# Adapter diagonals of set 0 laid from w0 plus ones, in place of transposes of x, in a float32 gated MLP with per-sequence adapters

### What is the reference?

```python
w = weights[idx]                              # 32 x 32 for each sequence
x = x + einsum('bct,bcd->bdt', x, w)          # x1, layer 0
def lora(x, W, A, B):                         # rank 16, A and B by the sequence's adapter
    return x @ W + (x @ A[idx]) @ B[idx]
gate, up = lora(x, Wg, Ag, Bg), lora(x, Wu, Au, Bu)   # 256 -> 1024
x = x + lora(silu(gate) * up, Wd, Ad, Bd)             # 1024 -> 256
```

### What was edited?

`ident_c`, 128x32 with a one where the column is the partition modulo 32, is now made directly by a memset and four selects, and the 128x128 `ident` is gone. VectorE and GpSimd each add `ident_c` to half of w0 (`add_ones`), and all diagonals are copied from `w0_one`, once both halves are done. The four transposing steps `turn_x` are gone, the four `l0` run one behind the other, `spread_idx` runs behind them, and the first run of warm-up calls is 7 long and not 8.

```diff
-    WARM, WARM_MORE = 8, 1
+    WARM, WARM_MORE = 7, 1
@@ diagonal
             if g < 2:
                 eng.wait_ge(zero_ready, 1)
-                eng.wait_ge(w0_in, 16)
+                eng.wait_ge(w0_one_ready, 2)
             elif g >= GU:
-                eng.wait_ge(w0_one_ready, 1)
                 eng.wait_ge(x1T_done, g - GU + 1)
-            whole = w0_rep if g < GU else w0_one
...
+        def add_ones(eng, half_n):
+
+            ns = slice(half_n * N // 2, (half_n + 1) * N // 2)
+            eng.wait_ge(ident_c_ready, SG)
+            eng.wait_ge(w0_in, 16)
+            eng.tensor_tensor(w0_one[:, ns], w0_rep[:, ns], ident_c[:].unsqueeze(1).to_broadcast([P, N // 2, C]), ALU.add
+                              ).then_inc(w0_one_ready, 1)
@@ gpsimd
-            pool.memset(ident[:], 0.0).then_inc(ident_step, 1)
-            pool.wait_ge(ident_step, 1)
-            pool.affine_select(out=ident[:], in_=ident[:], compare_op=ALU.not_equal, fill=1.0, base=0,
-                               pattern=[[-1, P]], channel_multiplier=1).then_inc(ident_ready, 1)
+            pool.memset(ident_c[:], 0.0).then_inc(ident_step, 1)
+            for s in range(SG):
+                pool.wait_ge(ident_step, s + 1)
+                ones = pool.affine_select(out=ident_c[:], in_=ident_c[:], compare_op=ALU.not_equal, fill=1.0,
+                                          base=-s * C, pattern=[[-1, C]], channel_multiplier=1)
+                ones.then_inc(ident_c_ready if s == SG - 1 else ident_step, SG if s == SG - 1 else 1)
             pool.memset(w0_diag[:], 0.0).then_inc(zero_ready, 1)
             pool.wait_ge(idx_in, 16)
             first = [adapters(ENG.Pool, g) for g in POOL_DIAG[:2]]
-            pool.wait_ge(ident_ready, 1)
+            add_ones(pool, 1)
             for g, ns in zip(POOL_DIAG[:2], first):
                 diagonal(pool, g, ns)
-            for s in range(SG):
-                last = pool.tensor_copy(ident_c[s * C:(s + 1) * C], ident[s * C:(s + 1) * C, s * C:(s + 1) * C])
-            last.then_inc(ident_c_ready, 1)
-            pool.wait_ge(ident_c_ready, 1)
-            pool.tensor_tensor(w0_one[:], w0_rep[:], ident_c[:].unsqueeze(1).to_broadcast([P, N, C]), ALU.add
-                               ).then_inc(w0_one_ready, 1)
@@ tensor
-            def turn_x(g):
...
-                if g >= GU:
-                    pe.wait_ge(x_in[3], 16)
+                pe.wait_ge(x_in[(0, 1, 2, 2)[g] if g < GU else 3], 16)
...
             warm(WARM)
-            turn_x(0)
-            l0(0)
+            for g in range(GU):
+                l0(g)
             spread_idx()
-            turn_x(1)
-            l0(1)
-            turn_x(2)
-            l0(2)
-            turn_x(3)
-            l0(3)
             warm(WARM_MORE)
@@ vector
             first = [adapters(ENG.DVE, g) for g in DVE_DIAG]
+            add_ones(dve, 0)
```

More of the change, by code:

```diff
@@ L73, in cond_resid_kernel @@
         act_warm = sb("act_warm", [P, 1])
-        ident = sb("ident", [P, P])
         pe_warm = sb("pe_warm", [P, P])
@@ L133, in cond_resid_kernel @@
         ident_step = sem("ident_step")
-        ident_ready = sem("ident_ready")
         row_ready = sem("row_ready")
@@ L348, in diagonal @@
                 last = eng.tensor_copy(w0_diag[at, g % GU, at],
-                                       whole[at, bass.ds(n, 1), :].rearrange("p a c -> p (a c)"))
+                                       w0_one[at, bass.ds(n, 1), :].rearrange("p a c -> p (a c)"))
             last.then_inc(diag_ready[0 if g in DVE_DIAG else 1], 1)
+        def add_ones(eng, half_n):
[4 more added lines that the diff above has]
+                              ).then_inc(w0_one_ready, 1)
         @block.gpsimd
@@ L576, in l0 @@
                 for k in range(K):
-                    mm = pe.matmul(ps[:, k], x_by_k[:, k], w0_diag[:, g % GU], start=(g >= GU and k == 0), stop=True,
+                    mm = pe.matmul(ps[:, k], x_by_k[:, k], w0_diag[:, g % GU], start=(k == 0), stop=(k == K - 1),
                                    skip_group_check=True)
```

### Where does the old version spend its time?

How to read it: one execution, slowest core, us unless ns; L and a number is a source line. 1 busy time by engine, 2 the same in 40 slices (tenths; PEclk the granted TensorE clock), 3 DMA queues, 4 the chain that set the end, 5 groups by cost and what they waited for, 6 DMA issues and landing times.

```text
span 115.8 us, 2000 instructions
## 1 busy us (share of the span) xinstructions
PE 111.9 (97%) x601; PEld 99.2 (86%) x601; DVE 63.4 (55%) x147; ACT 49.8 (43%) x106; POOL 24.0 (21%) x77
## 2 busy tenths in 40 slices
PE   6999999999999999999999999999999999999990
PEld 6999888888888889999989888888888889999980
DVE  3657964867687776468594534433242243425531
ACT  4076666635768553236434163422432242333220
POOL 4788000062000040432631107000000000020240
PEclk9999999999999999999999999999999999999997
DMA  3999996894223443002316334100000000001102
GB/s 77 332 287 268 260 241 97 209 304 155 56 60 68 112 123 90 0 0 67 74 33 172 68 89 125 58 0 0 0 6 0 0 0 0 0 0 45 48 6 91
DMA packets 17932, 10.48 MB, mean 91 GB/s; under 512 B 9986, under 2 KB 17282, under 8 KB 17922
## 3 DMA queue, kind: packets, MB, share of 16 engines
q1 hardware_dynamic: 17634, 10.10, 33.9%
q10 hardware_dynamic: 288, 0.26, 0.8%
HBM read 8.26 MB, written 2.10 MB: 89 GB/s over the span
## 4 chain that ended last, share of the span: by engine, by line
PE 58%; issue 33%; POOL 3%; DVE 2%; POOLq 1%; ACT 1%; DVEq 0%
PE y_ps L690 4%; PE y_ps L692 4%; PE y_ps L691 4%; PE gate_ps L636 4%; PE gate_ps L638 4%; PE up_ps L638 4%; PE gate_ps L642 4%; PE up_ps L636 4%; PE up_ps L642 4%; PE gate_ps L546 3%; POOL out_sb L392 3%; PE gate_ps L577 2%; PE up_ps L653 1%; PE up_ps L651 1%; PE gate_ps L653 1%
## 5 line engine op out<-in xcount | busy, mean ns | idle before, releaser
L872 DVE TENSOR_TENSOR sg<-up_ps,sg 128x512 f32<-128x512 f32 x16 | 11.1, 692 | 25.6 <-PE up_ps L653 21.7
L470 ACT ACTIVATE hT_hi<-sg 128x512 fp32r<-128x512 f32 x16 | 10.1, 631 | 22.8 <-DVE sg L872 22.8
L690 PE MATMUL y_ps<-wdx,hT_hi 128*128 128x320 f32 (+1 forms) x64 | 19.8, 309 | 0.0
L691 PE MATMUL y_ps<-wdx,hT_hi 128*128 128x320 f32 (+1 forms) x64 | 19.7, 307 | 0.0
L692 PE MATMUL y_ps<-wdx,hT_lo 128*128 128x320 f32 (+1 forms) x64 | 19.7, 308 | 0.0
L382 POOL COPY ad_grp<-ad_raw 128x128 f32 x32 | 9.6, 341 | 44.8 <-DVE wdx L858 32.4
L464 ACT ACTIVATE sg<-gate_ps 128x512 f32<-128x512 f32 x16 | 9.6, 598 | 10.1 <-PE gate_ps L653 7.8
L876 DVE TENSOR_TENSOR hT_lo<-sg,hT_hi 128x512 fp32r<-128x512 f32 x16 | 11.0, 690 | 4.9 <-ACT hT_hi L470 4.9
L392 POOL TENSOR_TENSOR out_sb<-out_sb,x_tok 128x256 f32<-128x256 f32 x7 | 5.2, 739 | 41.0 <-ACT out_sb L482 41.0
L691 PEld LDWEIGHTS y_ps<-wdx,hT_hi 128*128 128x128 f32 x64 | 12.0, 188 | 0.1
L690 PEld LDWEIGHTS y_ps<-wdx,hT_hi 128*128 128x128 f32 x64 | 12.0, 188 | 0.1
(11 more groups left out here) (141 smaller groups left out, 209.9 us busy)
## 6 DMA issues: line engine op xcount, KB each, us to landing
w_raw<-in_Wg SPq DMA_DIRECT2D x4, 256.0 KB, 5.0
w_raw<-in_Wu SPq DMA_DIRECT2D x4, 256.0 KB, 5.5
b_raw<-in_B_all SPq DMA_DIRECT2D x8, 128.0 KB, 5.0
w_raw<-in_Wd SPq DMA_DIRECT2D x2, 512.0 KB, 6.1
bd_raw<-in_B_all SPq DMA_DIRECT2D x32, 32.0 KB, 1.8
out_dram<-x_blk SPq DMA_DIRECT2D x32, 32.0 KB, 1.6
x_tok<-out_dram SPq DMA_DIRECT2D x8, 128.0 KB, 2.3
out_dram<-out_sb SPq DMA_DIRECT2D x8, 128.0 KB, 1.7
```

The costliest lines, as they stand in the source:

```text
L470: act.activation(hT_hi[:, j % KK], sg[:, j % 2], ACT.Copy).then_inc(hT_hi_ready, 1)
L690: pe.matmul(ps, hT_hi[:, t, group(g)], hi, start=(start and t == ts[0]), stop=False, skip_group_check=True)
L691: pe.matmul(ps, hT_hi[:, t, group(g)], lo, start=False, stop=False, skip_group_check=True)
L872: dve.tensor_tensor(sg[:, j % 2], up_ps[j % 2][:], sg[:, j % 2], ALU.mult).then_inc(h_ready, 1)
```

### How long did it take before?

| | before |
|---|---|
| median of 3 runs | 117.94 us (117.38 to 117.96) |
| the profiled execution's own time | 117.6 us |
| its span in the profile | 115.8 us |
| mean granted clock of TensorE | 0.994 |
| TensorE busy | 111.9 us, 97% of the span |
| VectorE busy | 63.4 us, 55% |
| ScalarE busy | 49.8 us, 43% |
| GpSimd busy | 24.0 us, 21% |

### What did the forecast say?

TensorE was taken to bound the front; removing two groups' transposes (0.43 us each) and one warm-up (0.47 us), against some 0.4 us idle, gave 0.9 us, nearly all reaching the end: 117.0 us, range 116.3 to 117.9 us.

### Did it help?

Run time went down by 0.56%.

The changed kernel took 117.26 us (median of 20 executions, 116.64 to 120.66), the kernel before 117.82 us in the same comparison (20 executions, 117.13 to 118.48). The ratio is 0.9944 with a 95% interval of 0.9923 to 0.9964: a small gain, 0.66 us by the ratio and 0.56 us by the medians. Three of the 20 executions took 118.4 to 120.7 us and are not in the ratio.

What follows compares the result with a forecast made beforehand.

Steps and rivals of the forecast that it cites:

- The likeliest outcome: Whole kernel: faster by over 0.5%, chance 0.68, against 0.21 for within 0.5% and 0.11 for slower.
- The start of the first product: Front: GpSimd's add ends near 3.75 us, first diagonal at about 4.75 us, TensorE idles some 0.4 us, loads at 4.8 us.
- The step that failed: Front, group 1's product: finished near 6.1 us against 7.0 us now, a gain of 0.9 us.
- The transposes of two groups: TensorE's front: removing the transposes takes away 0.43 us for each of the first two groups.
- The warm-up call: TensorE's start: one of eight warm-ups taken away, 0.47 us, so the warm-up would end at 4.38 us.
- The index product and the second warm-up call: Behind the products: the index product and remaining warm-up come while ScalarE rounds A, and cost nothing.
- Nearly all reaches the end: After the front: PE has no wait long enough to absorb the 0.9 us gain, so nearly all reaches the end.
- The way to the other side: Before the first product: new idle lowers the clock for ranks and first tiles, about 119.0 us; slower had chance 0.11.

### Why was the prediction right in direction and too large in size?

**The forecast and the time.** The prediction had 117.0 us, 0.9 us below the 117.94 us of three runs. The changed kernel took 117.26 us, and the gain was 0.56 us by the medians and 0.66 us by the ratio. The kernel before took 117.82 us in that comparison, 0.12 us less than in the three runs, and this luck brought the time nearer to the forecast. The likeliest outcome, faster by over 0.5%, came by a narrow margin: 0.56%, with an interval from 0.36% to 0.77%.

**The main cause.** In the kernel before, TensorE worked without a gap from 1 us on. ScalarE rounds x1 of groups 0 and 1 and then A, the adapters' matrices that the ranks are computed with; so the end of group 1's product set when it could go on to A, and with it what follows. The change leaves the start of the first useful matmul where it was (4.83 us, when the first block is ready, against 4.85 us in the chain of before) and takes two things out of the stretch between it and the end of group 1's product: the transposes of groups 0 and 1, which were two matmul instructions each, and the index product, which moved behind group 3. Group 1's product so ended at 6.28 us and not 6.97 us, A's rounding began at 6.60 us and not 7.29 us, and the last addition, the last instruction of the span, began at 112.47 us and not 113.20 us. The gain is made before 7 us and is carried to the end.

**What it is worth at the same clock.** TensorE's clock rose to its high level at 5.16 us in one profile of the kernel before and at 6.26 us in another, and the last addition moved by 0.49 us with it, from 113.20 to 113.69 us. In two profiles of the changed kernel it rose at 5.39 and 6.59 us, and the last addition moved by 0.55 us. So about half the delay of the rise is lost. Brought to a rise at 5.39 us by that half, the kernel before has its last addition at 113.32 and 113.26 us, and the changed one at 112.47 and 112.42 us: an estimated 0.84 us apart.

The parts add up to nearly that. At the high clock a transpose pair behind other matmuls takes 0.23 us in the chain (group 2 in the kernel before), two pairs 0.46 us. The index product takes 0.33 us, and the pair behind it took 0.43 us, 0.20 us more than such a pair elsewhere: together 0.53 us. Against this stands the start on an idle engine: with the clock low throughout, the first eight products took 2.08 us, 0.37 us more than twice the 0.85 us of the next four; with the clock high throughout they took 1.10 us from the start of the first, 0.15 us more than eight steps of 0.118 us. With about 0.2 us for it, an estimate between these two, 0.8 us is left.

The median moved by 0.56 us and the ratio by 0.66 us. That the rise comes before 4.83 us in some executions, where the changed kernel only waits and gains nothing from it while the kernel before gains half of it, would explain the rest. The fastest executions of the two kernels, 117.13 and 116.64 us, lie 0.49 us apart, which fits. No profile of the unaltered changed kernel with so early a rise was taken, so that is argued and not shown.

**The start of the first product.** The prediction had GpSimd's add from 3.3 to 3.75 us, 0.4 us of idle TensorE and a start at 4.8 us. It was 3.34 to 3.80 us, 0.41 us and 4.83 us. Two errors cancel within this: the copies began 0.21 us behind the add and not at once, and four of them took 0.79 us and not 0.96 us.

**The step that failed** is the size at the front: group 1 was to finish near 6.1 us against 7.0 us, a gain of 0.9 us. It was 6.28 and 6.82 us in two profiles, against 6.97 and 7.45 us: 0.69 and 0.63 us. Two things were wrong in it. The transposes of two groups were taken at 0.43 us each, 0.86 us, as the chain of the kernel before has them. But the first pair ran mostly at the low clock and the second behind the index product, and at the high clock the two are 0.46 us; that the index product left the stretch, 0.53 us, was not counted among what is taken away, and made up for most of this. And the prediction took the clock of one profile for the kernel's own: the eight matmuls behind the wait took 1.45 and 1.99 us and not 1.3 us, because the clock was still at its low level when they began. With the clock high from 4.12 us, in a kernel that copied the blocks without waiting for the adds, they took 1.10 us.

**The warm-up call** was taken off at 0.47 us, of which some 0.4 us came back as idle time. It was no gain in the changed kernel: with eight calls again the first product started at 4.82 us and the time was 117.10 us, ratio 0.9922 (0.9896 to 0.9949) beside 0.9944 (0.9923 to 0.9964). In the kernel before, where nothing waited behind it, the same cut alone measured 0.9962 (0.9936 to 0.9988), 0.45 us by the ratio; two of its steps at the high clock are 0.24 us, which lies in the interval. A reader who had only this number could take the cut for most of the gain, but what it buys there, the changed kernel spends waiting for its blocks.

**The transposes alone.** Leaving them out of the kernel before gave a ratio of 0.9989 (0.995 to 1.0028), which shows nothing by time, as four of its twelve executions lie over 1 us above the other eight. Its profile has the last addition at 112.92 us with the clock high from 5.68 us; brought to 5.16 us by half the difference that is 112.66 us, 0.54 us earlier than before. Brought to the same rise, the whole change is worth 0.84 us, so an estimated 0.3 us more. The index product still stood ahead of group 1's product here: A's rounding began at 7.03 us, and TensorE, ready for the ranks at 7.88 us, took 0.90 us and not 0.48 us for their first four matmuls, waiting for it. This split rests on one trace, and the move of the index product was not run alone.

**The index product and the second warm-up call** were said to cost nothing in their new place, while ScalarE rounds A. The chain of waits does run through them, for 0.33 and 0.42 us. But the transposes of groups 2 and 3, 0.23 us each, are gone from there as well, and the ranks' second half still begins 0.63 us earlier, so no more than 0.06 us of the 0.69 us was lost there. What the prediction did not say is that the move itself was, by the split above, about a third of the gain.

**"Nearly all reaches the end"** was right: 0.69 us at group 1's product, 0.73 us at the last addition.

**The way to the other side**, an idle stretch before the first product that keeps the clock low, is a real one, only not at 0.4 us of idle as profiled. With four warm-up calls TensorE idled 1.7 us, the clock rose at 9.21 us, and the kernel took 118.31 us, ratio 1.0037 (1.0001 to 1.0074), where the changed kernel in the same comparison had 0.9942 (0.9907 to 0.9977): 1.1 us more, although its first product began no later. With 0.41 us idle the rise came at 5.39 and 6.59 us, and with none, eight calls, at 6.30 us. The executions of the changed kernel that took 118.4 us and more were not profiled, so whether the rise came late in them is open; of the twelve with eight calls none took over 117.6 us.

**What bounds the front now.** Without the wait for the adds group 1 was finished at 5.27 us, 1.0 us earlier, and the last addition began only 0.15 us earlier, at 112.32 us, with a ratio of 0.9928 (0.99 to 0.9955), no different from the changed kernel's. A's rounding stood idle 0.75 us until A had landed, and began at 6.44 us; group 2's product waited for x until 5.52 us. So the front had gained nearly all that was there: behind the blocks stand the loads, that of A first.

### What carries over to other kernels?

Where an engine works without a gap from its first instruction, look at the point that sets the next engine's start, and price both what is taken out ahead of it and what moves behind it, at the rate at which the engine runs there. A warm-up that hides behind a wait cost nothing here, and shortening it until the engine idled for 1.7 us cost 1.1 us. Before two single profiles are compared to a few tenths of a microsecond, find in each when the clock rose.

### What did the runs show of the hardware?

The moment of the rise was not the kernel's alone: the same program had it at 5.16 and at 6.26 us, the changed one at 5.39 and 6.59 us, with TensorE at work from 1.06 us on in all of them and idle for at most 0.41 us since. That moved the end by about 0.5 us, nearly as much as the change did; the executions of the kernel before spread over 1.35 us, 117.13 to 118.48 us. The Trainium skill says of this in "TensorE: Matmul & The Clock Gate", Part 1, that the monitor behind the clock runs freely and does not begin with the kernel, so that the transition falls differently in each execution. The traces agree with the second half of this, by 1.10 us between two executions of one program; the monitor itself is not in them.

The mean granted clock of the profile did not show the low stretch at all: in the kernel before it was 1.00 between 3.0 and 3.5 us, where weight loads took 333 ns and not 196 ns, and the kernel with four warm-up calls has a mean of 1.000 although it ran low until 9.21 us. In the views of the profile only the lengths of instructions of one shape told the two levels apart.

The landing of A, 256 KB issued at 2.05 us in each kernel, took 3.6 and 4.7 us in two profiles of the kernel before and 4.1 and 3.8 us in two of the changed one. With eight warm-up calls it took 5.1 us, and A's rounding then waited for it, by about 0.2 us, and not for x1.
